# Weighing four of eight token tiles of expert results on TensorE with diagonal matrices

### What is the reference?

```python
# layer 0: 64 experts, 4 per token; 1024 tokens of 256 values
y = yb[eid, jnp.minimum(pos, CAP - 1)] * (w * valid)[:, None]
out = jnp.zeros((N, Dx), x.dtype).at[tok].add(y)
...
# layer 1: 32 experts, 4 per token
def body(acc, inp):
    gu_w, dn_w, w_e = inp
    ...
    y = h @ dn_w.T
    return (acc + w_e[:, None] * y, None)
...
x = x + _L0_ffn_ref(_layernorm(x, axis=-1), ...)
x = x + _L1_xattn_ref(ctx_1024, _layernorm(x, axis=-1), ...)
x = x + _L1_ffn_ref(_layernorm(x, axis=-1), ...)
```

### What was edited?

Tiles 4 to 7 of both layers go to TensorE. ScalarE makes sixteen diagonal matrices (identity times a column of weights) after the last copy of results; TensorE multiplies each with the results of one choice and tile, and adds the four choices in PSUM; VectorE adds each pair from PSUM to `xr` in one instruction. VectorE weighs tiles 0 to 3 as before. GpSimd no longer takes part. The loads come in the order 0, 1, 6, 7, 2, 3, 4, 5. Between the last copy and the weighing TensorE runs 85 filler products in layer 0 and 110 in layer 1. In layer 0, four statistics instead of two come after the last addition.

```diff
-DVE_TILES = 6
+DVE_TILES = 4
+COMBINE_ORDER = (0, 1), (2, 3)
+LATE_TILES = 6, 7, 4, 5
...
-        "layer 1's tokens": 24}
+        "layer 1's tokens": 24, "results": (85, 110)}
...
+        diagonals = [xbT[:].rearrange("p b c t -> p (b c t)")[:, n * P:(n + 1) * P] for n in range(2 * TOPK)]
+        diagonals += [sh_silu[:].rearrange("p b t -> p (b t)")[:, n * P:(n + 1) * P] for n in range(2 * TOPK)]
+        def diagonal(a, k):
+            return diagonals[LATE_TILES.index(a) * TOPK + k]
...
-                sp.wait_ge(moe0.combined, DVE_TILES)
+                sp.wait_ge(moe0.combined, TILES)
                 load(0)
                 load(1)
...
-                for a in (0, 1, 2, 3, 6, 7, 4, 5):
+                for a in (0, 1, 6, 7, 2, 3, 4, 5):
                     sp.dma_start(results(moe, a), by_choice[:, :, a, :]).then_inc(results_loaded[a // 2], 16)
...
-                for a in range(0, TILES, 2):
-                    if a < DVE_TILES:
-                        sp.wait_ge(moe1.combined, a + 2)
-                    else:
-                        sp.wait_ge(moe1.late_combined, a + 2 - DVE_TILES)
+                for a, tiles in ((0, 2), (2, 4), (6, 6), (4, 8)):
+                    sp.wait_ge(moe1.combined, tiles)
                     sp.dma_start(dst_tokens(out)[:, a:a + 2, :], xr[:, a:a + 2, :]).then_inc(out_stored, 16)
...
-            def combine(moe):                       # GpSimd
-                for k in range(TOPK):
-                    for a in range(DVE_TILES, TILES):
-                        pool.wait_ge(moe.scaled, k * (TILES - DVE_TILES) + a - DVE_TILES + 1)
-                        ins = nc.gpsimd.tensor_tensor(xr[:, a, :], xr[:, a, :], results(moe, a)[:, k, :], ALU.add)
...
+            def weigh_late(moe):                    # TensorE, after the experts (and layer 0's shared outputs)
+                pe.wait_ge(moe.y_copied, moe.steps)
+                keep_warm(bank[2], WARM["results"][0 if moe is moe0 else 1])
+                pe.wait_ge(moe.diagonals_ready, 1)
+                for n, tiles in enumerate(((6, 7), (4, 5))):
+                    pe.wait_ge(results_loaded[tiles[0] // 2], 64 if moe is moe1 else 32)
+                    for a in tiles:
+                        for k in range(TOPK):
+                            ins = mm(bank[n][:, a % 2 * D:(a % 2 + 1) * D], diagonal(a, k), results(moe, a)[:, k, :],
+                                     start=(k == 0), stop=(k == TOPK - 1))
+                    ins.then_inc(moe.late_weighed, 1)
...
                 pe.wait_ge(moe0.sh_y_added, 4)
-                pe.wait_ge(results_loaded[2], 32)
                 keep_warm(bank[7], WARM["mixer's norm"])
...
-                act.wait_ge(moe.sh_y_added, 4)      # ScalarE
-                for k in range(TOPK):
-                    for a in range(DVE_TILES, TILES):
-                        if k == 0:
-                            act.wait_ge(results_loaded[a // 2], 64 if moe is moe1 else 32)
-                        run(results(moe, a)[:, k, :], results(moe, a)[:, k, :], ACT.Copy, scale=wts[:, k, a:a + 1]
-                            ).then_inc(moe.scaled, 1)
+                act.wait_ge(moe.y_copied, moe.steps)
+                for a in LATE_TILES:
+                    for k in range(TOPK):
+                        ins = run(diagonal(a, k), ident[:], ACT.Copy, scale=wts[:, k, a:a + 1])
+                ins.then_inc(moe.diagonals_ready, 1)
...
-                for first in range(0, DVE_TILES, 2):    # VectorE
+                for tiles in COMBINE_ORDER:
...
+                for n, (a, b) in enumerate(((6, 8), (4, 6))):
+                    dve.wait_ge(moe.late_weighed, n + 1)
+                    v.tensor_tensor(xr[:, a:b, :], xr[:, a:b, :],
+                                    bank[n][:, a % 2 * D:].rearrange("p (a d) -> p a d", d=D), ALU.add
+                                    ).then_inc(moe.combined, b - a)
+                dve.wait_ge(moe.combined, TILES)
```

More of the change, by code:

```diff
@@ L353, in __init__ @@
                 self.combined = sem(f"combined{n}")
-                self.scaled = sem(f"results_scaled{n}")
-                self.late_combined = sem(f"late_combined{n}")
+                self.diagonals_ready = sem(f"diagonals_ready{n}")
+                self.late_weighed = sem(f"late_weighed{n}")
         y_stored = [sem(f"y_stored_{k}") for k in range(STORES)]
@@ L514, in _ @@
                 else:
-                    sp.wait_ge(moe0.combined, DVE_TILES)
-                    sp.wait_ge(moe0.late_combined, TILES - DVE_TILES)
+                    sp.wait_ge(moe0.combined, TILES)
                 sp.dma_start(dst_tokens(out), xr[:]).then_inc(out_stored, 16)
@@ L669, in expert_tokens @@
                         store(s)
-            def combine(moe):
-                for k in range(TOPK):
-                    for a in range(DVE_TILES, TILES):
-                        pool.wait_ge(moe.scaled, k * (TILES - DVE_TILES) + a - DVE_TILES + 1)
-                        ins = nc.gpsimd.tensor_tensor(xr[:, a, :], xr[:, a, :], results(moe, a)[:, k, :], ALU.add)
[L677 to L682, removed]
             if stop >= 2:
@@ L686, in _ @@
                 expert_tokens(moe0)
-                combine(moe0)
             if stop >= 4:
@@ L690, in _ @@
                 expert_tokens(moe1)
-                combine(moe1)
         @block.tensor
@@ L1112, in feed_forward @@
                     shared_out(moe)
+                weigh_late(moe)
             if stop >= 2:
@@ L1857, in feed_forward @@
                     dve.wait_ge(moe.sh_y_added, 4)
-                for first in range(0, DVE_TILES, 2):
+                for tiles in COMBINE_ORDER:
                     for k in range(TOPK):
-                        for a in (first, first + 1):
+                        for a in tiles:
                             if k == 0:
@@ L1873, in feed_forward @@
                     if moe is moe0:
-                        dve.wait_ge(moe.combined, first + 2)
-                        for a in (first, first + 1):
+                        dve.wait_ge(moe.combined, tiles[-1] + 1)
+                        for a in tiles:
                             steps.mark(v.bn_stats(stats[:, a, :], xr[:, a, :]))
-                dve.wait_ge(moe.combined, DVE_TILES)
-                dve.wait_ge(moe.late_combined, TILES - DVE_TILES)
+                for n, (a, b) in enumerate(((6, 8), (4, 6))):
[4 more added lines that the diff above has]
+                dve.wait_ge(moe.combined, TILES)
             if stop >= 2:
```

### What did one profiled run look like?

One profiled execution on the slowest core, in us unless ns is written; L12 is line 12 of the kernel. 1 busy time (PEld: TensorE's weight loads), 2 busy tenths in 40 slices (PEclk: granted clock), 3 DMA queues, 4 the chain that ended last, 5 costly groups with the idle time before them and its releaser, 6 DMA issues.

```text
span 632.8 us, 10379 instructions
## 1 busy us (share of the span) xinstructions
PE 541.5 (86%) x3356; PEld 405.8 (64%) x3356; DVE 392.2 (62%) x1090; ACT 355.3 (56%) x846; POOL 323.9 (51%) x255
## 2 busy tenths in 40 slices
PE   7999998999999999996997987855899969999700
PEld 5865676777777777775643765645854856777500
DVE  3943246688788879999872653338856715655443
ACT  4856688999899989998334322003423206666401
POOL 2000000577687778888227777723017753666613
PEclk9999899999999999997999799885899979999955
DMA  8886900013211311420095693159962236551172
GB/s 293 281 287 243 362 1 0 2 67 133 68 66 66 133 66 66 133 70 0 3 379 173 214 351 110 69 185 378 313 120 97 91 132 204 152 153 69 38 243 89
DMA packets 53245, 93.34 MB, mean 148 GB/s; under 512 B 5552, under 2 KB 41800, under 8 KB 52944
## 3 DMA queue, kind: packets, MB, share of 16 engines
q1 hardware_dynamic: 44112, 75.05, 35.4%
q0 software_dynamic: 6912, 15.61, 7.3%
q10 hardware_dynamic: 2176, 2.10, 1.0%
HBM read 68.62 MB, written 27.39 MB: 152 GB/s over the span
## 4 chain that ended last, share of the span: by engine, by line


## 5 line engine op out<-in xcount | busy, mean ns | idle before, releaser
L633 POOL DMA_INDIRECT results_dram<-yb,row_put x80 | 80.3, 1003 | 49.4 <-DVE yb L1822 30.8
L592 POOL TENSOR_TENSOR y_ssm<-y_ssm,weighted 128x1024 f32<-128x1024 f32 x32 | 75.5, 2362 | 43.1 <-DVE weighted L1515 42.9
L1509 DVE TENSOR_TENSOR_SCAN bank<-bank,drive 128x512 f32<-128x512 f32 x64 | 78.5, 1227 | 1.9 <-POOL drive L573 0.3
L573 POOL TENSOR_TENSOR drive<-du_sb,b_bc 128x1024 f32<-128x1024 f32 x32 | 75.6, 2364 | 2.6 <-DMA c_bc<-bc_dram 2.6
L1141 ACT ACTIVATE probs<-probs,negmax 128x256 f32<-128x256 f32 x128 | 63.3, 501 | 7.9 <-DVE negmax L1488 7.8
L1141 ACT ACTIVATE sh_up<-bank 128x192 f32<-128x192 f32 (+2 forms) x56 | 21.9, 391 | 81.4 <-PE bank L923 47.8
L801 PE MATMUL bank<-vo_w,attT 128*128 128x256 f32 x256 | 62.5, 388 | 1.2 <-ACT attT L1141 0.7
L793 PE MATMUL bank<-ctxT,qT 128*128 128x256 f32 (+1 forms) x256 | 62.4, 388 | 0.0
L849 PE MATMUL bank<-probsT,ctxN_cur 128*128 128x512 f32 x128 | 60.7, 597 | 1.3 <-ACT probsT L1141 1.3
L787 PEld LDWEIGHTS bank<-xnT,qk_w 128*128 128x128 f32 x256 | 48.6, 190 | 19.3 <-issue 13.9
L787 PE MATMUL bank<-xnT,qk_w 128*128 128x256 f32 (+1 forms) x256 | 60.6, 379 | 0.0
(11 more groups left out here) (198 smaller groups left out, 1106.3 us busy)
## 6 DMA issues: line engine op xcount, KB each, us to landing
ew<-in_experts_w SPq DMA_DIRECT2D x16, 768.0 KB, 7.7
b_bc<-bc_dram SPq DMA_DIRECT2D x16, 512.0 KB, 3.6
c_bc<-bc_dram SPq DMA_DIRECT2D x16, 512.0 KB, 4.7
slots_dram<-zeros SPq DMA_DIRECT2D x3, 2048.0 KB, 16.1
ew<-in_experts_gu SPq DMA_DIRECT2D x1, 6144.0 KB, 27.9
fold_w<-in_fold_w SPq DMA_DIRECT2D x8, 640.0 KB, 6.4
results_dram<-zeros SPq DMA_DIRECT2D x2, 2048.0 KB, 15.9
xb<-results_dram SPq DMA_DIRECT2D x8, 512.0 KB, 8.9
```

The lines of the kernel that those rows point to most:

```text
L573: nc.gpsimd.tensor_tensor(drive[:, c, :], du_sb[:, c, :], b_bc[:, BC_BUF[j], :], ALU.mult).then_inc(drive_set, 1)
L592: nc.gpsimd.tensor_tensor(y_ssm[:, c, :], y_ssm[:, c, :], weighted[:, c, :], ALU.add).then_inc(y_added, 1)
L633: nc.gpsimd.indirect_dma_start(out=moe.results, out_offset=bass.IndirectOffsetOnAxis(ap=row_put[:, 2 * s + u:2 * s + u + 1], axis=0), in_= ...
L1509: v.tensor_tensor_scan(bank[STATE_BANK][:], bank[DECAY_BANK[h]][:], drive[:, c, r], 0.0, ALU.mult, ALU.add).then_inc(scan_done, 1)
```

### How long did it take before?

| | before |
|---|---|
| median of 3 runs | 637.02 us (634.99 to 638.42) |
| the profiled execution's own time | 634.55 us |
| its span | 632.8 us |
| PE busy | 541.5 us (86%) |
| DVE busy | 392.2 us (62%) |
| ACT busy | 355.3 us (56%) |
| POOL busy | 323.9 us (51%) |
| mean granted TensorE clock | 0.934 |

### What was expected?

Only the return of the experts' results was taken to bound each layer's end. Layer 1's +6.1 less 0.7 and layer 0's +5.7 less 1 to 1.5 gave 5.4 + 4.4 = 9.8 us: 646.5 us, 8 in 10 between 641.5 and 651.

### Faster or slower?

Slower: a run takes 1.4% more time than it did.

The changed kernel takes 644.63 us (median of 4 runs, 642.82 to 649.44), the kernel before 636.06 us (median of 4, 634.99 to 638.42): ratio 1.0141, 95% interval 1.0077 to 1.0205. It is slower by 8.6 us.

The account below looks back on a forecast made before the run.

Parts of the forecast that it names:

- The length of the fillers: Filler products ahead of the weighing, 85 in layer 0 and 110 in layer 1: 0.22 us each at full clock.
- The weighing: TensorE's weighing at each layer's end: 3.5 us a pair, 7.0 for both, then about 0.7 for the addition from PSUM.
- Layer 0's end: Fillers from 419.4 to 438.1, then weighing, addition and four statistics: last statistics at 447.3 against 441.56, +5.7 us.
- What a warm TensorE gives back behind layer 0: Transposes and fillers behind the weighing, which ran partly at half clock, give back 1 to 1.5 us.
- Layer 1's end up to VectorE: Fillers end at 623.4, then both pairs and the addition: VectorE ends at 631.2 against 625.05, +6.1 us.
- The tail behind VectorE: End of the span after VectorE's last instruction: one store instead of two gives back about 0.7 us.
- The way to the other side: Fillers run faster or start earlier, ending before each layer's last pair: 633 us; faster by over 0.5% given 0.07.
- The gain of the weighing alone: Weighing on TensorE without the fillers' delay would end 1.4 us earlier in each layer.

### Why was the prediction right, and which step failed?

The forecast was 646.5 us, from a loss of 9.8; on the median then known, 637.02 us, that loss gives 646.8, and the 0.3 between them has no reason given. Measured were 644.63 us, 8.6 above the kernel before, and 9.5 between the spans. The main cause was named: filler products that TensorE runs before the weighing outlast the loads. Shown: with the fillers cut from 85 and 110 to 45 and 63, and nothing else, the kernel took 630.49 us, 14.1 us less, and TensorE then waited for the last pair's load in both layers. With layer 1's fillers alone cut, layer 0's 85 kept, it took 635.76 us: of the 14.1 us 8.9 are layer 1's by the medians and 5.3 layer 0's, where the traces show 7.4 to 8.2 and 7.0. That is more than the loss of 8.6, because something else in the change gains.

- **The length of the fillers** was put at 0.22 us a product. It measured 24.83 us for 110, 0.226 each. Right. The granted clock was 1.00 over all of it; TensorE went straight from its last work into the fillers. The Trainium skill, "TensorE: Matmul & The Clock Gate", What's actually happening, says that the throttled state of 1.2 GHz is the default and activity releases it to 2.4 GHz; the trace agrees, with 0.50 before the change from 602 to 632 us, where TensorE had no work, and 1.00 here.
- **The weighing**: 7.0 us for two pairs and 0.7 for the addition were forecast; 6.9 and 0.69 came.
- **Layer 0's end**: +5.7 us forecast, +5.9 measured from the last copy to the last statistics. Right. The text on the change says that four statistics instead of two come last; in fact four follow the last weighing in both kernels (1.5 us before, 1.4 after, to the end of the last). These two precede the two at 440.83 in the kernel before:

```profile
440.16 0.75 DVE L1877 BATCH_NORM_STATS2 stats<-xr 128x6 f32<-128x256 f32 x2
```

- **What a warm TensorE gives back behind layer 0**, 1 to 1.5 us forecast: failed. It gave nothing, and the stretch grew by 0.7. Between layer 0's last statistics and layer 1's last copy the changed kernel needs 158.5 us, the kernel before 157.8. The transposes of the mixer wait for VectorE's norm in both (their first starts 4.82 us behind the last statistics in both traces). The fillers behind them do end earlier, but the next norm on VectorE sets the pace there: from its statistics to the routing products it is 7.57 us before and 7.55 after. Then the granted clock of the changed kernel fell, about 20 us behind the last statistics, to 0.53 and 0.61 in two stretches of 2 us where the kernel before had 1.00, though TensorE was busy in them and in the 4 us ahead of them. Eight products that run ahead of the routing's counts took 5.38 us instead of 3.68, and VectorE's first instruction behind the counts came 0.75 us later. The chain of waits of the changed kernel passes through these products. This is no scatter: the stretch takes 158.5 to 158.6 us in the traces of the changed kernel and of its two versions with fewer fillers, and 157.8 in both traces of kernels that leave layer 0 as it was. It takes 159.8 without fillers and 161.2 with the late memset told below. Why the clock fell there is open.
- **Layer 1's end up to VectorE**: +6.1 forecast, +6.9 measured. Right but for the fillers' own length: 24.0 us were taken (110 times 0.22 is 24.2), 24.83 measured.
- **The tail behind VectorE**: this step failed in mechanism. The prediction put the 7.7 us between VectorE's last instruction and the end down to the two stores, and gave back 0.7 for one store less. The change gave back 5.2. SyncE was done 3.2 us behind VectorE before and 2.3 after, so one store less gave back 0.8, as forecast; the other 4.5 are a wait that the prediction did not have. In the kernel before SyncE had the last store at 628.2 and waited to 632.6 for GpSimd, whose drain at the program's end outlasts its last instruction by 9.1 us. With one 0.1 us memset put late on GpSimd in the changed kernel the wait came back (SyncE done at 646.7, end at 650.3); with GpSimd's additions (and ScalarE's scaling for them) taken out of the kernel before in layer 1 alone, VectorE weighing all eight tiles and TensorE none, the time fell from 635.41 to 631.27 us.
- **Not in the sum**: 1.2 us ahead of layer 0's last copy, in code that the change does not touch. Two kernels that are the same up to there, the one before and the one in which VectorE weighs all of layer 1, reach that copy at 408.96 and 410.46, and the changed program with the late memset reaches it at 411.68 where the changed kernel has 410.13, so this is the scatter between single traces. The good total is partly luck: the 4.5 us that were missing at the tail are offset by this 1.2, by the 0.7 between the layers together with the 1 to 1.5 that were not given back there, and by the 0.8 of layer 1.
- **The way to the other side** said that fillers which end before the last pair would make 633 us. The kernels with 45 and 63 fillers and with none took 630.49 and 628.66, lower, and for a reason that the sentence did not have. The gain of the weighing alone was put at 1.4 us a layer; from the last pair's load on it measures 1.1 (4.5 us instead of 5.6). With 45 and 63 fillers that brings VectorE's end in layer 1 forward by only 0.5 us (25.2 against 25.7 behind the last copy; 24.4 in the trace with 85 and 63) and layer 0's last statistics by 1.1 (31.5 against 32.6). The larger part, the 4.5 us of the drain, is GpSimd's absence from the end.

For VectorE's slow last pair the Trainium skill, "SBUF — State Buffer", Who interferes with whom, states that a VectorE instruction with two SBUF inputs contends with a GpSimd instruction that reads SBUF. The traces agree: 0.70 us a weighing beside GpSimd's additions, 0.45 without them.

### What carries over to other kernels?

Count filler products in microseconds at the clock they will run at, and end them before the data is there. What they run beyond it goes onto the critical path: 47 fewer in layer 1, 10.6 us at 0.226 each, took 7.4 to 8.9 us off. One pair at half clock cost 2.9 us here, all but 1.1 of it hidden behind the last load. Look at the end of the program engine by engine: in the two kernels here whose last work on GpSimd ended less than nine microseconds before SyncE was done (623.47 against 628.2, 641.07 against 646.7), it held the end although no data depended on it. A stretch at the end that the timeline leaves blank (4.5 us here) deserves the view of the queues' own instructions before it is put down to a DMA.

### What did the runs show of the hardware that was not expected?

- GpSimd's drain at the end of the program runs on for 9.0 to 9.1 us behind its last instruction, whether that was an addition of two operands (623.47 to 632.6), a scatter by index (611.4 to 620.5) or a memset of one column (641.07 to 650.2). VectorE's drain took 17 ns, and ScalarE's ended with its last instruction (619.8 in the kernel before).
- A cold TensorE hardly cost anything in these tails: after 16.2 us of idle the first pair took 6.58 us at a granted clock of mostly 0.50, the second 3.62 us at 1.00, and the kernel without fillers was not slower than the one with 45 and 63 (628.66 against 630.49 us).
- The granted clock can fall while TensorE is busy: about 20 us behind layer 0's last statistics it was 0.53 and 0.61 in stretches in which TensorE was busy throughout, and eight products took 5.38 us instead of the 3.68 at 1.00. What let it fall is not shown.
